# Reading the branch number first, with a prefetch hint, and a new instruction order on the even cores

## The diff under test

Each engine now waits for the branch number first, reads it into a register and marks the place where a hint tells which way the coming branch goes. Then it runs the common work (constants on GpSimd, the warm-up matmuls on TensorE), then it branches. Before, the common work came first and the number was read just ahead of the branch. The helper by_role holds this for all four engines. The lists of common pieces stay as they are. The number in memory is inverted: 1 on even cores, 0 on odd ones, and 0 now leads to the second program. The order strings of the even cores (FIRST) are new for all four engines; those of the odd cores are the same apart from line breaks.

```diff
 FIRST = {
     "pe": """
-S.cent S.var C.taps C.warm4 M.cent S.px1 S.px0 S.pz1 S.pz0 S.xp M.var S.dt1 S.dt0 S.B M.px0 M.px1 M.pz1 C.warm2 M.pz0 C.warm6
-M.xp C.warm1 C.warm4 M.dt0 M.dt1 S.C N.px1 N.px0 N.pz1 N.pz0 A.B0 A.C0 S.sum A.B1 A.C1 A.B2 A.C2 S.out N.xp A.B3 A.C3 N.dt0 A.B4
...
+S.cent C.taps S.var S.px1 S.px0 S.pz1 M.cent S.pz0 S.xp M.var S.dt1 S.dt0 S.B M.px1 M.px0 M.pz1 C.warm4 M.pz0 C.warm2 M.xp
+C.warm6 M.dt1 M.dt0 C.warm1 C.warm4 N.px1 S.C N.px0 N.pz1 N.xp A.B0 A.C0 S.sum A.B1 N.pz0 A.C1 A.B2 S.out A.C2 A.B3 A.C3 A.sum0
...
     "dve": """
-C.pick
-C.aneg C.conv S.norm C.wh0 S.bdr S.bhi S.blo C.wh1 C.wh2 S.re0 S.re1 M.norm S.dl S.dx S.sd0 C.wh3 S.sd1 S.su1 S.su0 M.bdr M.bhi
...
+C.pick C.aneg C.conv S.norm C.wh0 S.bhi S.bdr S.blo C.wh1 C.wh2 M.norm S.re1 S.re0 S.dl S.dx S.sd0 C.wh3 S.sd1 S.su1 M.bdr M.bhi
...
+        def by_role(e, k, common, first, second):
+
+            e.wait_ge(role_in, 16)
+            near = e.to_reg(e.value_load(role_sb[0:1, 0:1]))
+            ahead = e.mark_branch_hint_location(near)
+            common()
+            e.br_eq(near, 0, on_true=f"__if_{k}_false", on_false=f"__if_{k}_true").branch_hint(ahead)
+            for half, program in (("true", first), ("false", second)):
+                with nc.body(f"__if_{k}_{half}", valid_engines=[e.engine]):
+                    e.sem_inc(arrived, 1)
+                    program()
+                    e.br(f"role_{k}_end")
+            nc.switch_bb(f"role_{k}_end")
...
-            te.wait_ge(*ROLES[0].G.after("C.mean"))
-            for _ in range(WARM):
-                te.matmul(bank(3, 0, P), mean_w[:, :], mean_w[:, :], start=True, stop=True)
-            te.wait_ge(role_in, 16)
-            second = te.value_load(role_sb[0:1, 0:1])
-            with te.If_eq(te.to_reg(second), 0):
-                te.sem_inc(arrived, 1)
-                program(ROLES[0])
-            with te.Else():
-                te.sem_inc(arrived, 1)
-                program(ROLES[1])
+            def warmed():
+                te.wait_ge(*ROLES[0].G.after("C.mean"))
+                for _ in range(WARM):
+                    te.matmul(bank(3, 0, P), mean_w[:, :], mean_w[:, :], start=True, stop=True)
+
+            by_role(te, 4, warmed, lambda: program(ROLES[0]), lambda: program(ROLES[1]))
...
-        maps.append({"extra": extra, "own": own, **shared, "role": np.full((1, 1), second, np.int32)})
+        maps.append({"extra": extra, "own": own, **shared, "role": np.full((1, 1), 1 - second, np.int32)})
```

More of the change, by code:

```diff
@@ L59 @@
     "pe": """
-S.cent S.var C.taps C.warm4 M.cent S.px1 S.px0 S.pz1 S.pz0 S.xp M.var S.dt1 S.dt0 S.B M.px0 M.px1 M.pz1 C.warm2 M.pz0 C.warm6
-M.xp C.warm1 C.warm4 M.dt0 M.dt1 S.C N.px1 N.px0 N.pz1 N.pz0 A.B0 A.C0 S.sum A.B1 A.C1 A.B2 A.C2 S.out N.xp A.B3 A.C3 N.dt0 A.B4
-A.sum0 A.C4 A.sum1 A.B5 S.fm0 N.dt1 S.fv0 C.count A.C5 C.warm107 A.B6 A.C6 S.gp1 S.vp0 S.vp1 S.gp0 A.sum2 A.B7 A.sum3 A.sum4
-A.C7 S.vp3 B.B0 A.sum5 B.C0 C.warm104 S.vp2 B.B1 S.gp2 B.C1 A.sum6 S.gp3 C.warm102 B.B2 A.sum7 B.C2 B.sum0 S.h0 B.B3 B.C3 S.h3
@@ L64 @@
[L64 to L67, removed]
@@ L68 @@
-T.pt2 T.att2 T.diff B.gp4 B.vp4 B.vp5 B.gp5 T.ow B.vp6 B.gp6 B.vp7 B.gp7 A.fm1 A.fv1 B.h4 B.h7 B.h6 A.vp4 A.gp4 A.vp5 A.gp5
-B.hh4 B.hh6 A.gp7 A.vp7 A.gp6 A.vp6 B.hh7 A.h4 A.h6 A.h7 B.dn1 A.hh4 A.hh7 A.hh6 A.dn1
+S.cent C.taps S.var S.px1 S.px0 S.pz1 M.cent S.pz0 S.xp M.var S.dt1 S.dt0 S.B M.px1 M.px0 M.pz1 C.warm4 M.pz0 C.warm2 M.xp
+C.warm6 M.dt1 M.dt0 C.warm1 C.warm4 N.px1 S.C N.px0 N.pz1 N.xp A.B0 A.C0 S.sum A.B1 N.pz0 A.C1 A.B2 S.out A.C2 A.B3 A.C3 A.sum0
+A.B4 S.fm0 N.dt1 N.dt0 A.C4 S.fv0 A.sum1 A.B5 A.C5 C.warm107 C.count A.B6 A.sum2 S.gp1 S.vp0 S.gp0 A.C6 S.vp1 A.sum3 A.B7 A.C7
@@ new lines @@
+A.sum4 B.B0 C.warm104 B.C0 A.sum5 B.B1 S.gp3 S.gp2 A.sum6 B.C1 S.vp3 A.sum7 S.vp2 B.B2 B.C2 S.h0 B.B3 C.warm102 B.C3 A.out B.B4
+B.sum0 S.h2 S.h3 B.C4 B.B5 B.sum1 B.C5 S.hh0 B.sum2 B.B6 B.sum3 B.C6 S.hh3 S.hh2 A.fm0 B.B7 S.dn0 A.fv0 T.co B.sum4 T.vo B.C7
+B.sum5 T.ci B.sum6 T.vi B.sum7 A.gp1 A.vp1 T.k T.v A.vp0 T.q A.gp0 T.kk T.vv A.gp3 A.vp3 A.vp2 A.gp2 T.ck B.out T.vk B.fm0 T.vit
+B.fv0 T.qq0 T.rep T.cq0 T.vq0 B.vp1 B.gp0 B.vp0 B.gp1 T.logit0 A.h0 B.vp3 B.gp2 T.pt0 B.gp3 B.vp2 T.att0 A.h2 T.qq1 A.h3 T.cq1
@@ L70 @@
+T.vq1 B.h0 T.logit1 B.h2 B.h3 A.hh0 B.hh0 B.hh3 T.pt1 B.hh2 T.att1 A.hh2 T.qq2 A.hh3 T.cq2 B.dn0 T.vq2 B.fm1 T.logit2 B.fv1
+A.dn0 T.pt2 B.gp5 T.diff B.vp5 B.gp4 B.vp4 T.att2 B.vp7 T.ow B.gp7 B.vp6 B.gp6 A.fm1 A.fv1 B.h4 B.h7 B.h6 A.gp5 A.vp4 A.vp5
+A.gp4 B.hh4 B.hh7 A.vp7 A.gp7 A.gp6 A.vp6 B.hh6 A.h4 A.h7 A.h6 B.dn1 A.hh4 A.hh6 A.hh7 A.dn1
 """,
     "act": """
-C.aexp S.sq S.ln S.rs S.sx1 S.sx0 S.sz1 M.sq S.sz0 M.ln S.ab0 S.ab1 M.rs S.se S.sl M.sx0 C.rest1 M.sx1 C.rest0 M.sz1 M.sz0
-S.exps C.rest3 M.ab0 M.ab1 M.re1 C.rest2 M.se M.re0 M.sl N.sx0 N.sx1 A.dec0 A.dec1 A.cc0 A.dec2 N.sz1 A.cc1 N.sz0 A.dec3 A.cc2
@@ L74 @@
[L74 to L81, removed]
+C.aexp S.sq S.ln S.rs S.sx1 S.sx0 S.sz1 M.sq S.sz0 M.ln M.rs S.ab1 S.ab0 S.se S.sl C.rest0 M.sx1 M.sx0 C.rest1 M.sz1 M.sz0
@@ new lines @@
+S.exps M.ab1 M.ab0 M.re1 M.se M.re0 M.sl N.sx1 C.rest2 C.rest3 N.sx0 N.sz1 A.dec0 A.cc0 A.dec1 A.dec2 N.sz0 A.cc1 A.dec3 A.cc2
+A.cc3 A.dec5 A.dec4 N.re1 S.fs0 N.re0 N.ab0 S.fl0 N.ab1 S.fr0 A.cc4 N.se N.sl A.dec7 A.cc5 A.dec6 S.si0 A.cc6 S.si1 A.cc7 B.dec0
+B.dec1 B.cc0 B.dec2 B.cc1 S.si3 S.si2 B.dec3 B.dec4 B.cc2 S.gt1 S.ge1 S.ge0 S.gt0 B.cc3 B.dec5 S.ge2 S.ge3 B.cc4 S.gt3 S.gt2
+B.dec6 B.cc5 B.dec7 S.gg1 S.gg0 B.cc6 S.gg2 A.fs0 S.gg3 A.fl0 T.sqo B.cc7 A.fr0 T.lno T.rso T.sqi T.lni T.rsi A.si1 A.si0 A.si3
@@ new lines @@
+A.si2 T.sqk T.lnk T.rsk B.fs0 B.fl0 B.fr0 T.sqq0 T.lnq0 T.rsq0 B.si0 B.si1 T.exp0 A.ge0 A.gt1 A.gt0 A.ge1 B.si2 B.si3 A.ge2
+A.gt2 T.sqq1 T.lnq1 T.rsq1 A.ge3 B.ge0 B.gt1 B.gt0 A.gt3 B.ge1 B.gt2 B.ge3 B.ge2 B.gt3 T.exp1 B.gg3 B.gg2 A.gg1 A.gg0 B.gg1
+B.gg0 A.gg2 A.gg3 T.sqq2 T.lnq2 T.rsq2 T.abs B.fs1 T.exp2 B.fl1 B.fr1 B.si5 B.si4 B.si7 B.si6 A.fs1 A.fl1 A.fr1 B.gt4 B.ge4
+B.ge5 B.gt7 B.ge6 B.gt5 B.gt6 B.ge7 A.si5 A.si4 A.si7 A.si6 B.gg6 B.gg5 B.gg4 A.ge4 A.gt5 A.ge5 A.gt4 A.gt6 B.gg7 A.ge7 A.ge6
@@ L82 @@
+A.gt7 A.gg5 A.gg4 A.gg6 A.gg7
 """,
     "dve": """
-C.pick
-C.aneg C.conv S.norm C.wh0 S.bdr S.bhi S.blo C.wh1 C.wh2 S.re0 S.re1 M.norm S.dl S.dx S.sd0 C.wh3 S.sd1 S.su1 S.su0 M.bdr M.bhi
-M.blo S.ss0 S.ss1 M.dl S.sg0 S.sg1 M.dx A.u0 C.some A.scan0 S.y1 A.keep0 A.u1 S.y0 A.scan1 S.yz A.u2 A.keep1 A.scan2 N.bdr A.u3
-A.keep2 S.res A.scan3 N.bhi A.u4 N.blo A.keep3 A.scan4 S.fn0 A.u5 A.keep4 S.fh0 A.scan5 S.fx0 C.known A.u6 A.keep5 N.dl A.scan6
-S.mu1 A.u7 A.keep6 N.dx A.scan7 S.mu0 B.u0 S.hi1 A.keep7 B.scan0 S.hi0 S.lo1 B.u1 S.mu2 B.scan1 S.lo0 S.hi2 B.u2 A.y1 S.mu3 A.y0
@@ new lines @@
+M.blo S.su0 S.ss0 S.ss1 M.dl S.sg1 S.sg0 M.dx N.bhi A.u0 C.some A.scan0 S.y1 A.u1 A.keep0 S.y0 A.scan1 S.yz A.keep1 A.u2 N.blo
+A.scan2 S.res A.keep2 A.u3 N.bdr A.scan3 A.u4 A.keep3 A.scan4 S.fn0 A.u5 A.keep4 S.fh0 A.scan5 S.fx0 C.known A.u6 N.dl A.keep5
+A.scan6 S.mu0 A.u7 A.keep6 N.dx A.scan7 S.mu1 B.u0 A.keep7 S.hi1 B.scan0 S.lo1 S.hi0 B.u1 B.scan1 S.lo0 S.mu3 S.mu2 A.y1 B.u2
+A.y0 S.hi3 S.hi2 S.lo3 S.lo2 B.scan2 A.yz B.u3 B.scan3 S.ll1 S.ll0 B.u4 B.scan4 S.ll3 S.ll2 B.u5 A.res B.scan5 B.u6 B.scan6 B.u7
@@ new lines @@
+S.fres0 B.scan7 T.no A.fn0 A.fh0 T.ni T.qa A.fx0 T.ka B.y0 B.y1 A.mu1 T.k T.v A.hi1 T.q A.mu0 T.kz B.yz A.hi0 T.vi A.lo1 B.res
+A.mu2 A.lo0 A.hi2 T.nk T.visb T.qz0 B.fn0 B.fh0 T.vrep B.fx0 T.nq0 A.mu3 A.hi3 T.mx0 B.mu0 T.sub0 B.mu1 A.lo2 A.lo3 T.sm0 T.rc0
+T.prb0 T.ptc0 A.ll0 T.atc0 B.hi0 T.qc0 T.qz1 B.mu3 B.mu2 B.hi1 B.lo0 B.hi2 B.hi3 B.lo1 A.ll1 B.lo2 T.nq1 B.lo3 T.mx1 B.ll0 A.ll2
+A.ll3 B.ll1 T.sub1 B.ll2 B.ll3 T.sm1 T.rc1 T.prb1 T.ptc1 T.atc1 T.qc1 T.qz2 B.fres0 T.nq2 T.df1 T.mx2 T.sub2 T.sm2 T.rc2 T.prb2
@@ L97 @@
+B.fn1 B.fh1 B.fx1 T.ptc2 A.fres0 T.ma T.lim T.brk T.old T.kp B.mu5 T.atc2 T.sel B.mu4 T.xatt B.hi5 B.lo5 B.mu7 B.hi4 B.mu6 B.lo4
+B.hi6 B.hi7 B.lo6 B.lo7 A.fn1 A.fh1 B.ll4 A.fx1 B.ll5 B.ll6 B.ll7 A.mu5 A.mu4 A.hi5 A.hi4 A.lo5 A.lo4 A.mu7 A.mu6 A.hi6 A.hi7
+A.lo6 A.lo7 A.ll4 A.ll5 A.ll6 B.fres1 A.ll7 A.fres1
 """,
     "pool": """
-T.bd0 T.qpad S.pad M.hist C.wl0 C.wl1 C.wl3 C.wl2 S.cut A.g0 A.g1 A.pa0 A.g2 T.bd2 A.g3 A.pa2 A.g4 A.pa4 A.g5 A.g6 A.pa6 A.g7
-B.g0 B.pa0 B.g1 B.g2 B.pa2 B.g3 A.ob B.g4 T.bd1 B.pa4 B.g5 B.g6 B.pa6 T.cgroup B.g7 T.kblk T.vblk0 T.vblk1 B.ob
+S.pad C.wl0 M.hist C.wl1 C.wl3 C.wl2 S.cut A.g0 A.g1 A.pa0 A.g2 A.pa2 A.g3 T.bd1 A.g4 A.pa4 A.g5 A.g6 A.pa6 T.qpad A.g7 B.g0
@@ L101 @@
+B.pa0 B.g1 B.g2 B.g3 B.pa2 B.g4 A.ob T.cgroup B.g5 T.bd2 B.pa4 B.g6 B.pa6 B.g7 T.bd0 T.kblk B.ob T.vblk1 T.vblk0
 """,
@@ L124 @@
     "dve": """
[L125 to L134, removed]
+C.pick C.wh0 P.norm C.conv C.wh1 C.wh2 M.norm C.wh3 P.bhi P.bdr P.blo P.re0 M.bhi M.blo C.aneg M.bdr P.re1 P.dl P.R0 P.R1 M.dl
+P.dx M.dx A.u0 P.acc1 C.some P.acc0 A.scan0 P.acc2 A.u1 P.acc3 P.acc4 A.scan1 P.acc6 P.acc5 A.keep1 A.keep0 P.V7 P.acc8 P.acc7
```

(13 more changed lines are left out.)

## What the kernel has to compute

```python
x = x + mamba(layernorm(x))       # in-projection, 4-tap convolution, silu, selective scan over time with 16 states
x = x + ffn(layernorm(x))         # ternary weights: silu(w1 x) * (w2 x), gelu(h1 .), gelu(h2 .), w3
x = x + attention(layernorm(x))   # 16 heads of 8; only the first 16 positions interact, up to 3 rounds, stopped early by a mean over all batches
x = x + ffn(layernorm(x))         # the same weights again
```

## Where the time went without the edit

| what | value |
|---|---|
| time, median of 3 (lowest to highest) | 213.41 us (210.88 to 213.46) |
| profiled execution: time, span of its slowest core (core 4) | 214.8 us, 213.2 us |
| spans of the even cores 0, 2, 4, 6 | 204.9, 211.4, 213.2, 204.2 us |
| spans of the odd cores 1, 3, 5, 7 | 199.0, 199.5, 200.3, 200.9 us |
| core 4 busy: TensorE matmul, VectorE, ScalarE, GpSimd | 87%, 63%, 65%, 33% |

### Profiler output for the unedited kernel

How to read it: one execution, slowest core, us unless ns; L and a number is a source line. 1 busy time by engine, 2 the same in 40 slices (tenths; PEclk the granted TensorE clock), 3 DMA queues, 4 the chain that set the end, 5 groups by cost and what they waited for, 6 DMA issues and landing times.

```text
span 213.2 us, 2904 instructions; the slowest of 8 cores (199.0 to 213.2 us)
## 1 busy us (share of the span) xinstructions
PE 185.2 (87%) x941; PEld 146.0 (68%) x941; DVE 135.0 (63%) x302; ACT 138.4 (65%) x275; POOL 70.4 (33%) x50
## 2 busy tenths in 40 slices
PE   6699998989499799787989979987799989899980
PEld 6359787869353694546937745765798976689970
DVE  0130790887999769999798956738726216958300
ACT  2404729979965786978457834757879465797730
POOL 0132665000486656884837780260000000000000
PEclk9655559879655757998579799969979969999998
DMA  3994000000000000000000000000000000000011
GB/s 77 308 365 125 0 3 0 0 2 5 0 0 0 0 0 0 3 0 2 2 0 0 5 0 0 0 0 3 2 0 3 0 0 0 5 0 0 0 32 32
DMA packets 1977, 5.17 MB, mean 24 GB/s; under 512 B 227, under 2 KB 867, under 8 KB 1956
## 3 DMA queue, kind: packets, MB, share of 16 engines
q1 hardware_dynamic: 1956, 4.92, 7.3%
HBM read 4.66 MB, written 0.26 MB: 23 GB/s over the span
## 4 chain that ended last, share of the span: by engine, by line
PE 39%; DVE 9%; ACT 5%; issue 2%; DVEq 0%; ACTq 0%
PE PS L1244 38%; DVE U L950 1%; ACT L599 1%; DVE EP L1024 1%; ACT cs L704 1%; DVE front L985 1%; ACT EP L735 1%; DVE PS L928 1%; DVE fb L1034 1%; DVE EP L1053 0%; ACT fa_t L735 0%; DVE fa L1034 0%; DVE fb L1029 0%; DVE one_role L1125 0%; DVE front L995 0%
## 5 line engine op out<-in xcount | busy, mean ns | idle before, releaser
L523 POOL TENSOR_TENSOR U<-U,cs 128x1024 f32<-128x1024 f32 x16 | 38.6, 2414 | 35.9 <-DVE carried L955 24.7
L599 ACT ACT_TABLE_LOAD x33 | 42.3, 1283 | 3.1 <-DMA role_sb<-role 2.6
L1244 PE MATMUL PS<-U,M 128*128 128x512 f32 x48 | 29.2, 732 | 1.7 <-DVE front L985 1.7
L694 ACT ACTIVATE A<-front,a_neg 128x256 f32<-128x256 f32 x64 | 27.0, 497 | 0.1
L1244 PE MATMUL PS<-front_rounded,pick 96*128 96x256 f32 x64 | 20.7, 423 | 6.0 <-ACT cs L704 5.0
L1244 PE MATMUL PS<-fb,WH 128*128 128x256 f32 x160 | 23.8, 303 | 1.8 <-DVE EP L1024 1.6
L1244 PEld LDWEIGHTS PS<-fb,WH 128*128 128x128 f32 x160 | 21.9, 209 | 3.2 <-DVE EP L1024 2.4
L928 DVE TENSOR_TENSOR PS<-front,PS 128x512 f32<-128x512 f32 x32 | 20.7, 690 | 4.5 <-PE PS L1244 4.1
L1244 PEld LDWEIGHTS PS<-front_rounded,pick 96*128 96x128 f32 x64 | 13.0, 244 | 14.6 <-issue 14.2
L1244 PE MATMUL PS<-fa,WH 128*128 128x256 f32 x160 | 22.6, 288 | 0.1
L950 DVE TENSOR_TENSOR_SCAN U<-A,carried,PS 128x256 f32<-128x256 f32 x32 | 21.3, 728 | 0.4
(11 more groups left out here) (187 smaller groups left out, 303.8 us busy)
## 6 DMA issues: line engine op xcount, KB each, us to landing
U<-fmats SPq DMA_DIRECT2D x4, 640.0 KB, 8.8
M<-mats SPq DMA_DIRECT2D x1, 704.0 KB, 12.9
M<-mats SPq DMA_DIRECT2D x1, 360.0 KB, 5.9
x_extra<-extra SPq DMA_DIRECT2D x1, 256.0 KB, 4.9
x_own<-own SPq DMA_DIRECT2D x1, 256.0 KB, 5.1
outT<-EP SPq DMA_DIRECT2D x2, 128.0 KB, 2.8
w_in<-w_x SPq DMA_DIRECT2D x1, 128.0 KB, 4.8
t_rep<-rep SPq DMA_DIRECT2D x1, 128.0 KB, 12.4
```

What stands on the lines that cost most here:

```text
L523: ended(pool.tensor_tensor(u, u, c, ALU.mult), h)
L599: act.preload_act_table_set({"ln": "natural_log_exp_and_others", "silu": "silu_and_others", "gelu": "gelu_and_others"}[name])
L694: ended(act.activation(A[:, (MIX[h].before + p) % NA, d, s, :], FRONT[FRONT_OF[h]].dl[:, d, :], ACT.Exp, scale=a_neg[:, d, n:n + 1]), h)
L1244: return te.matmul(out, w, x, start=start, stop=stop, **kw)
```

## Forecast, written ahead of the run

The even cores were taken to set the end (core 4: 213.2 us). With 1 to 2.5 us from the front and zero behind it, 213.4 minus about 2.9, including a little for the clock, gave 210.5 us, range 205 to 215.5.

## Measured

| | before | after |
|---|---|---|
| time, median (lowest to highest) | 213.38 us (210.88 to 213.46) | 203.94 us (202.10 to 207.62) |
| slowest even core, profiled execution | 213.2 us | 195.6 us |
| slowest odd core, profiled execution | 200.9 us | 205.8 us |

The account below looks back on a forecast made before the run.

Parts of the forecast that it names:

- The reshuffling behind the front: Even cores' changed order after the attention front, from the scans on: counted as zero, give or take 3 us.
- The earlier taps and the moved filler: Even cores' front: tap product about 0.9 us sooner, 2.08 us filler no longer ahead of the convolutions; 1 to 2.5 us gained.
- the early clock of the slow even cores: TensorE clock early in the kernel on slow even cores: if it rose to core 0's, up to 8 us would go.
- Reading the branch number first: Kernel start: warm-up would still end near 6.0 us, before core 4's input; about nothing, perhaps half a microsecond lost elsewhere.
- The rival: Ahead of the front's convolution: TensorE idles without the filler, half clock spreads and lasts; some 217.5 us; slower by over 2%: 0.17.

## Looking back

### Why the prediction was wrong: the order behind the front was counted as zero

The main cause of the gain is the new order of the even cores behind their front, that is from the scans on. With this part alone, beside the new branch part, the slowest even core went from 206.2 to 196.3 us. With the new order of the front alone it stayed at 206.0 us. In the traces the gain shows as some 5 us less of waiting for ScalarE in the scans and as a higher TensorE clock behind them. The time fell less than the even cores did, because the odd cores, whose order did not change, took over the end at about 201.5 us.

- **The reshuffling behind the front counted as zero, give or take 3 us.** This step failed. It was worth 9.9 us on the slowest even core, and it came in two stages. In the scans it took 4.7 us off core 0, and there VectorE's idle time fell by 3.8 us. Over the even cores of all six kernels VectorE waited 7.0 to 10.5 us for ScalarE in this stage with the old order and 2.1 to 2.6 us with the new one, while its waits for TensorE stayed between 2.7 and 6.5 us. This goes with the order and not with the clock: two cores with a clock of 0.85 in this stage took 90.3 us with the old order and 82.2 us with the new one. In attention and feed-forward the new order took 3.8 us off core 0: TensorE's idle time stayed at about 7 us, while its busy time fell by 4.3 us with a granted clock of 1.00 (2.4 GHz throughout) instead of 0.92. That stage goes with the clock and hardly with the order itself: two cores that ran the same old order took 68.4 us at 0.90 and 64.8 us at 0.97, and a core with the new order at 0.97 took 64.6 us. Why the new order keeps the clock up is not settled. On core 0 before, the clock fell three times in this stage, each time behind pauses of TensorE (at 132, 144 and 173 us); after, TensorE paused as well, for all of 133 to 134 us, and the clock stayed at 1.00.
- **The earlier taps and the moved filler, worth 1 to 2.5 us.** The start came out so, the gain at the end did not. Over the 12 even cores with each front the first scan started at 45.8 us on average with the old one and 44.0 with the new, one execution of each kernel. On core 0 nothing was gained: the convolution of the attention front started 1.7 us sooner, took 3.65 us instead of 1.90, and ended when it had ended before. The front's order alone moved the slowest even core by 0.2 us.
- **If the early clock of the slow even cores rose to that of core 0, up to 8 us would go.** On core 4 the clock from 12 to 26 us rose from 0.50 to 0.88, and the first scan started at 44.57 us instead of 50.44. This is one core of one execution each: with the new order alone, two even cores still ran 16 matmuls there at half speed (3.62 us instead of 1.97), and the time was 203.57 us all the same.
- **Reading the branch number first costs and saves about nothing.** For the time it came out so: the new order without it took 203.57 us, the whole change 203.94. Some of that is luck, as two effects that the forecast did not have work against each other. At the start the first real matmul went from 5.1 or 5.2 us to between 6.25 and 6.41 us on three of the four even cores, more than the half microsecond that was allowed for, because the warm-up took 3.6 to 3.8 us from 2.83 us on and not 3.45 from 2.56. At the end, behind the last VectorE operation, the even cores with the new branch part take 2.8 to 3.2 us instead of 4.8 to 5.5. With the branch part alone the slowest even core went from 208.2 to 206.2 us; the time's interval (0.960 to 1.015) holds no change.
- **The rival: the missing filler leaves TensorE idle, the half clock spreads to all even cores and lasts longer, 217.5 us.** Its first half came. TensorE is idle for 1.00 to 1.13 us ahead of the convolution, and all four even cores run the convolution at half speed, 3.56 to 3.65 us; before, core 0 took 1.90 us and core 6 2.65. It did not last long enough to cost time: the first scan came at 41.3 to 44.6 us on the even cores, against 43.6 to 50.4 before. From 12 to 26 us the clock went up from 0.50 to 0.88 on core 4, where TensorE was busy for 13.74 of the 14 us, and down from 0.89 to 0.69 on core 6.
- **The range.** The prediction does not work out its low end, 205 us; it lies near 213.4 - 8 = 205.4, all of the early clock and nothing else. With 9.9 us behind the front the even cores fell below the odd cores, which end at 199.0 to 200.9 us in the profile before, with a time 1.6 us above the longest span there. Once the even cores are below that, the time stops near 202 us, however much they gain. It stopped at 203.94.

The hint was of no visible use where a fetch may cost. On the odd cores ScalarE's first work behind the branch begins late for no reason that the profile names but issue. Core 3, before and then after:

```profile
6.72 1.28 ACT L599 ACT_TABLE_LOAD   x1 [6.72 <-issue]
```

```profile
7.88 1.28 ACT L604 ACT_TABLE_LOAD   x1 [7.88 <-issue]
```

On the even cores the same load starts at 2.56 and 2.64 us, right behind the branch number. The Trainium skill, page "Runtime: NRT & Kernel Launch", section "Instruction fetch mechanics", says that a taken branch to a place that has not been fetched stalls the engine until the fetch is done. The trace agrees with such a stall: some 4 to 5.6 us on the odd cores' ScalarE, in both kernels, and 1.2 us longer after the change on this core. That a fetch is what takes this time is not shown by a run. The slowest odd core ended about as before (202.1 us, then 201.5). A kernel without the hint but with the number read first was not tried.

### What to carry to other kernels

When two programs run side by side, the one that is not changed is the floor of the time: compute the gain of the slower cores only down to it. An order of some 200 pieces on an engine can't be costed from its first 30; compare where the critical engine stands in line behind work that waits for others, and treat the part not looked at as an open term with a wide range, not as zero. Stages can be told apart by joining two orders at a piece where both have done the same set of work.

### What the runs showed of the hardware that was not expected

- The same program at the same place ran at either clock level on different cores: from 12 to 26 us the granted clock was 0.50 on core 4 and 0.88 on core 0 of the kernel before, and the first scan came at 50.44 against 43.64 us. On core 2 the convolution of the attention front took 3.52 us there, as long as the 3.51 us on core 4, while its record of the clock says 1.00. After the change cores 0 and 4 show the same, 3.65 us at a recorded 1.00 from 12 to 16 us: the lengths of the matmuls are the safer sign.
- The part of the kernel that holds the branch changed the very end by 2 us, on the even cores only: 4.8 to 5.5 us behind the last VectorE operation with the old one, 2.8 to 3.2 us with the new one, on every even core of two and of four traces. Whether reading the number first, the hint or the way in which the two programs are joined at the end does it was not tried.
